# 16-head attention with two heads per pass of the array, maxima and exps over two banks, and an unrolled program

**Profiler page.** The page is one execution under the profiler, slowest core; times in us unless marked ns, Lnnn a source line. Parts: engine busy times, 40 slices in busy tenths (PEclk is TensorE's granted clock), DMA queues, the critical chain, the costliest instruction groups (busy, mean ns, idle before and its releaser), DMA issues. The chain is left out here.

```text
span 1801.4 us, 39931 instructions
## 1 busy us (share of the span) xinstructions
PE 1663.4 (92%) x9512; PEld 726.8 (40%) x9653; DVE 1341.7 (74%) x2803; ACT 1061.4 (59%) x1767; POOL 153.3 (9%) x488
## 2 busy tenths in 40 slices
PE   7999995997777999999999999999999999999976
PEld 3686883445443333333333333333333333332224
DVE  5656556456998899799799889979979988992025
ACT  2221112225663777777777777777777777778961
POOL 0000003002223000000000000000000000000110
PEclk9999997998998999999999999999999999999985
DMA  8531100110000000000000000000000000000000
GB/s 261 191 147 74 73 1 27 32 42 24 23 9 17 0 0 0 1 0 0 0 0 0 0 0 0 0 0 0 0 0 0 0 0 1 0 0 1 0 0 12
DMA packets 31650, 42.22 MB, mean 23 GB/s; under 512 B 4469, under 2 KB 27834, under 8 KB 30714
## 3 DMA queue, kind: packets, MB, share of 16 engines
q1 hardware_dynamic: 31610, 41.69, 6.9%
HBM read 41.16 MB, written 0.52 MB: 23 GB/s over the span
## 5 line engine op out<-in xcount | busy, mean ns | idle before, releaser
L1566 ACT ACTIVATE x_probs<-banks 128x512 f32<-128x512 f32 (+1 forms) x1530 | 847.4, 629 | 283.9 <-PE banks L1457 235.0
L1614 DVE TENSOR_REDUCE x_cmax<-banks 128x401 f32 x1792 | 895.5, 567 | 101.7 <-PE banks L1443 99.9
L1443 PE MATMUL banks<-kT,qa 128*128 (+1 forms) x1792 | 544.2, 335 | 15.9 <-issue 9.5
L1457 PE MATMUL banks<-x_qb,kT 128*128 128x512 bf16 (+1 forms) x1515 | 549.7, 382 | 8.3 <-ACT x_probs L1566 6.3
L1471 PE MATMUL banks<-x_probs,x_vt 128*32 128x512 f32 (+1 forms) x3264 | 436.0, 604 | 1.1 <-ACT x_probs L1566 1.1
L1457 PEld LDWEIGHTS banks<-x_qb,kT 128*128 (+2 forms) x1632 | 154.0, 97 | 468.9 <-issue 314.8
L1443 PEld LDWEIGHTS banks<-kT,qa 128*128 (+1 forms) x1792 | 174.8, 98 | 178.7 <-issue 59.6
L1414 POOL COPY x_vt<-v_nat 128x36 f32 (+1 forms) x408 | 88.1, 217 | 1067.0 <-PE banks L1471 1066.5
L1214 DVE TENSOR_REDUCE cmax<-banks 128x512 f32 (+2 forms) x208 | 129.6, 665 | 13.5 <-PE banks L1058 12.5
L496 ACT ACTIVATE a_pr<-a_ms,a_nmax 128x6404 f32<-128x6404 f32 x8 | 45.1, 5641 | 148.4 <-DVE a_nmax L393 148.4
L326 PE MATMUL banks<-a_pT,a_ctx 128*128 128x128 f32 (+1 forms) x816 | 109.7, 278 | 4.7 <-DVE a_pT L420 4.7
(11 more groups left out here) (234 smaller groups left out, 918.9 us busy)
## 6 DMA issues: line engine op xcount, KB each, us to landing
a_ms<-in_fside_1xSxS_dram SPq DMA_DIRECT2D x6, 3202.0 KB, 10.5
a_ms<-in_fside_1xSxS_dram SPq DMA_DIRECT2D x10, 512.0 KB, 4.5
a_chunk<-in_ctx_dram SPq DMA_DIRECT2D x12, 256.0 KB, 3.8
p_chunk<-in_ctx_dram SPq DMA_DIRECT2D x12, 256.0 KB, 2.8
a_ms<-in_fside_1xSxS_dram SPq DMA_DIRECT2D x1, 1154.0 KB, 5.6
m_w<-in_L_ffn_w_gate_dram SPq DMA_DIRECT2D x16, 64.0 KB, 1.9
m_w<-in_L_ffn_w_up_dram SPq DMA_DIRECT2D x16, 64.0 KB, 2.0
m_w<-in_L_ffn_w_down_dram SPq DMA_DIRECT2D x16, 64.0 KB, 1.9
```

The lines of the kernel that those rows point to most:

```text
L1443: pe.matmul(ps[MAXB + j % MB][:, 0:PN], qa_flat[:, bass.ds(row * P, P)], kT_flat[:, bass.ds((hg * 2 + half) * NK + min(j * PN, NK - PN), PN)],
L1457: pe.matmul(ps[banks[s % len(banks)]][0:rows, :], kT_flat[:, bass.ds((hg * 2 + h // 2) * NK + kt * P, rows)], qb[:, qh, h, :], start=True, ...
L1566: nc.scalar.activation(probs[0:rows, s % PB:s % PB + count, :], big[0:rows, bank:bank + count, :], ACT.Exp).then_inc(probs_ready, count)
L1614: nc.vector.tensor_reduce(cmax[:, bass.ds(row, 1), j:j + 1].rearrange("p r j -> p (r j)"), ps[MAXB + j % MB][:, 0:PN], AX_X, ALU.max).then ...
```

**Old kernel.**

| what | value |
|---|---|
| time, median of 3 runs | 1805.76 us (1805.63 to 1806.13) |
| span of the profiled execution | 1801.4 us, 39931 instructions |
| TensorE matmul busy | 1663.4 us (92%), 9512 instructions |
| VectorE busy | 1341.7 us (74%), 2803 instructions |
| ScalarE busy | 1061.4 us (59%), 1767 instructions |
| GpSimd busy | 153.3 us (9%), 488 instructions |
| maxima (L1614, VectorE) | 895.5 us busy, x1792, 567 ns each |
| exps (L1566, ScalarE) | 847.4 us busy, x1530, 629 ns each |
| pieces for the maxima (L1443, TensorE) | 544.2 us busy |
| scores (L1457, TensorE) | 549.7 us busy |
| weighing (L1471, TensorE) | 436.0 us busy |
| copies of V (L1414, GpSimd) | 88.1 us busy, x408 |

**Computes.**

```python
def _L1_xattn_ref(q, k, v, Wq, bq, Wk, bk, Wv, bv, Wo, bo):
    ...
    H, D = (NUM_HEADS, HEAD_DIM)                      # 16, 8
    qh = (q @ Wq.T + bq).reshape(B, Nq, H, D).transpose(0, 2, 1, 3)
    kh = (k @ Wk.T + bk).reshape(B, Nkv, H, D).transpose(0, 2, 1, 3)
    vh = (v @ Wv.T + bv).reshape(B, Nkv, H, D).transpose(0, 2, 1, 3)
    scale = D ** (-0.5)
    attn = jax.nn.softmax(jnp.einsum('bhqd,bhkd->bhqk', qh, kh) * scale, axis=-1)
    out = jnp.einsum('bhqk,bhkd->bhqd', attn, vh)
    ...
x = x + _L1_xattn_ref(_layernorm(x, axis=-1), ctx_1024, ctx_1024, ...)
```

**Modification.** Scores and pieces are issued as matmuls of 64 rows, one for each half of the array, and the queries are no longer padded (`qb`, `qm` hold two heads in the two halves). A piece is now two matmuls of 494 columns, one head each, into two banks, with one reduction over both banks; a unit has 104 of them, and the pieces run ahead of the unit boundary by four key tiles. In the first seven units the exps go two banks, one bank, two banks, one bank; in the eighth, three banks at a time. The weighing reads the values where they lie, nine columns a head, and the copies by GpSimd are gone. The output copy moves from VectorE to ScalarE and is turned three key tiles into the next unit, and all loops are unrolled.

```diff
-    PIECES = 16
-    PN = -(-NK // PIECES)
...
+    UNITS = G * QH
+    TILES = HG * KT
+    PIECES = 13
+    PN = 494
+    PAIR_ROWS = ROWS // 2
+    PER_UNIT = PAIR_ROWS * PIECES
+    PB = 12
+    LEAD = 4
+    SCB, ACC = 4, 7
+    SB = 3
+    TURN_AT, OUT_AT = 10, 3
+    LAST_TURN = KT - 2
+    assert PIECES * PN >= NK and PN % 2 == 0 and TILES % SB == 0 and TILES % PB == 0
...
-        qb = sb("x_qb", [P, QH, HG, BANK], BF16)
+        qb = sb("x_qb", [P, 2, HG // 2, BANK], BF16)
+        qm = sb("x_qm", [P, 2, HG // 2, BANK], BF16)
-        vt = sb("x_vt", [P, VB, HG, 32])
...
+        def half_of(h):
+            return slice(SLOT * (h % 2), SLOT * (h % 2) + SLOT)
+        def pieces_before(u, kt):
+            beside = KT - LEAD
+            if u == 0:
+                return min(kt * PER_UNIT // beside, PER_UNIT + max(0, kt - beside) * PER_UNIT // KT)
+            at = u * PER_UNIT + (kt + LEAD) * PER_UNIT // KT
+            return min(at, (UNITS - 1) * PER_UNIT)
+        WIDE_BANKS = [0, 1, 2, 4, 5, 6]
+        def score_bank(u, n):
+            return WIDE_BANKS[n % 6] if u == UNITS - 1 else SCB + n % SB
...
-            def fetch(u, hg, kt, slot, rows=P):
...
+            issued = [0]
+            freed = [None]
+            def turn(u, bank, done):
+                for pair in range(HG // 2):
+                    for t in range(QT):
+                        at = (u * QT + t) * HG + 2 * pair
+                        mm = pe.transpose(bank.bitcast(BF16)[:, (pair * QT + t) * P:(pair * QT + t + 1) * P],
+                                          qn[:, at:at + 2, :].rearrange("p h r -> p (h r)"), identb[:, :])
+                mm.then_inc(done, 1)
+            def group_free():
+                k = issued[0]
+                if k >= 2:
+                    pe.wait_ge(piece_maxed, k - 1)
+                return 2 * (k % 2)
+            def piece():
+                k = issued[0]
+                v, r = divmod(k, PER_UNIT)
+                v += 1
+                row, j = divmod(r, PIECES)
+                pair, t = divmod(row, QT)
+                bank = group_free()
+                if r == 0:
+                    pe.wait_ge(qm_kept, v)
+                if freed[0] is not None:
+                    pe.wait_ge(*freed[0])
+                    freed[0] = None
+                at = min(j * PN, NK - PN)
+                for i in range(2):
+                    half = slice(SLOT * i, SLOT * i + SLOT)
+                    mm = pe.matmul(ps[bank + i][:, 0:PN], qm[half, v % 2, pair, t * P:(t + 1) * P],
+                                   kT[half, (v // 2) * 2 + pair, at:at + PN], start=True, stop=True)
+                mm.then_inc(piece_ready, 1)
+                issued[0] = k + 1
+            def pieces_until(k):
+                while issued[0] < k:
+                    piece()
+            def turn_for_maxima(v):
+                bank = group_free()
+                turn(v, ps[bank], qm_turned)
+                freed[0] = (qm_kept, v)
+            def turn_for_scores(v):
+                bank = group_free()
+                pe.wait_ge(max_split, v + 1)
+                turn(v, ps[bank], qb_turned)
+                freed[0] = (qb_kept, v + 1)
+            def turn_output(u):
+                bank = 3 if u >= UNITS - 2 else group_free()
+                if u == UNITS - 1:
+                    pe.wait_ge(o_done, u)
                 pe.wait_ge(oT_kept, u + 1)
                 for t in range(QT):
-                    mm = pe.transpose(ps[ACC][:, t * P:(t + 1) * P], oT[:, t * P:(t + 1) * P], ident[:, :])
+                    mm = pe.transpose(ps[bank][:, t * P:(t + 1) * P], oT[:, t * P:(t + 1) * P], ident[:, :])
                 mm.then_inc(o_turned, 1)
+                freed[0] = (o_done, u + 1)
+            def score(u, n):
+                kt, h = divmod(n, HG)
+                hg = u // QH
+                if u == UNITS - 1:
+                    if n == 0:
+                        pe.wait_ge(piece_maxed, (UNITS - 1) * PER_UNIT)
+                    if n == SB:
+                        pe.wait_ge(probs_ready, u * TILES)
+                    if n >= 6 and n % 3 == 0:
+                        pe.wait_ge(probs_ready, u * TILES + n - 3)
+                elif n % SB == 0:
+                    if u > 0 or n > 0:
+                        pe.wait_ge(probs_ready, u * TILES + n - 1)
+                elif n % SB == 2:
+                    if u > 0 or n > SB:
+                        pe.wait_ge(probs_ready, u * TILES + n - 2)
+                half = half_of(h)
+                rows = tile_rows(kt)
+                pe.matmul(ps[score_bank(u, n)][0:rows, :], kT[half, hg * 2 + h // 2, kt * P:kt * P + rows],
+                          qb[half, u % 2, h // 2, :], start=True, stop=True).then_inc(scores_ready, 1)
+            def weigh(u, kt):
+                hg = u // QH
+                rows = tile_rows(kt)
+                pe.wait_ge(probs_ready, u * TILES + (kt + 1) * HG)
+                if kt == 0:
+                    if u == 0:
+                        pe.wait_ge(acc_zeroed, 1)
+                    else:
+                        pe.wait_ge(oT_kept, u)
+                for h in range(HG):
+                    mm = pe.matmul(ps[ACC][32 * h:32 * h + HD + 1, :], vn[0:rows, kt, hg * HG + h, :],
+                                   probs[0:rows, (kt * HG + h) % PB, :], start=kt == 0, stop=kt == KT - 1,
+                                   skip_group_check=True)
+                mm.then_inc(pv_done, HG)
             pe.wait_ge(max_split, 1)
-            turn_queries(pe, qn, identb, 0, ps[MAXB], qb_turned)
-            turn_queries(pe, qn, identb, 1, ps[MAXB + 2], qa_turned)
-            G = HEADS // HG
-            with pe.Fori(0, G - 1) as hg:
-                unit(hg * QH, 0, hg, hg * QH + 1, hg, hg * QH + 2)
-                unit(hg * QH + 1, 1, hg, hg * QH + 2, hg + 1, hg * QH + 3)
-            unit((G - 1) * QH, 0, G - 1, (G - 1) * QH + 1, G - 1)
-            unit((G - 1) * QH + 1, 1, G - 1, banks=LAST_BANKS)
+            turn(0, ps[0], qb_turned)
+            turn(1, ps[2], qm_turned)
+            pe.wait_ge(qb_kept, 1)
+            for u in range(UNITS):
+                for kt in range(KT):
+                    if kt == 0 and u > 0:
+                        pe.wait_ge(qb_kept, u + 1)
+                    first, last = pieces_before(u, kt), pieces_before(u, kt + 1)
+                    score(u, kt * HG)
+                    score(u, kt * HG + 1)
+                    pieces_until((first + last) // 2)
+                    score(u, kt * HG + 2)
+                    score(u, kt * HG + 3)
+                    pieces_until(last)
+                    if kt > 0:
+                        weigh(u, kt - 1)
+                    elif u > 0:
+                        weigh(u - 1, KT - 1)
+                    if kt == TURN_AT and u + 2 < UNITS:
+                        turn_for_maxima(u + 2)
+                    if kt == OUT_AT and u > 0:
+                        turn_output(u - 1)
+                    if kt == LAST_TURN and u + 1 < UNITS:
+                        turn_for_scores(u + 1)
+            weigh(UNITS - 1, KT - 1)
+            turn_output(UNITS - 1)
         @block.scalar
...
+            def keep_queries(q, bank, done, n, kept):
+                act.wait_ge(done, n)
+                nc.scalar.activation(q, ps[bank].bitcast(BF16).rearrange("p (a q) -> p a q", a=HG // 2),
+                                     ACT.Copy).then_inc(kept, 1)
+            def exp(u, n, count):
+                rows = tile_rows(n // HG)
+                act.wait_ge(scores_ready, u * TILES + n + count)
+                back = u * TILES + n + count - PB
+                if back > 0:
+                    act.wait_ge(pv_done, -(-back // HG) * HG)
+                bank = score_bank(u, n)
+                at = n % PB
+                nc.scalar.activation(probs[0:rows, at:at + count, :], big[0:rows, bank:bank + count, :],
                                      ACT.Exp).then_inc(probs_ready, count)
...
+            def keep_output(u):
+                act.wait_ge(pv_done, (u + 1) * TILES)
+                nc.scalar.activation(oT[:, :], ps[ACC][:, :], ACT.Copy).then_inc(oT_kept, 1)
+            def turned_bank(u, kt):
+                return 2 * (pieces_before(u, kt + 1) % 2)
+            keep_queries(qb[:, 0, :, :], 0, qb_turned, 1, qb_kept)
+            keep_queries(qm[:, 1, :, :], 2, qm_turned, 1, qm_kept)
+            for u in range(UNITS):
+                wide = u == UNITS - 1
+                n = 0
+                while n < TILES:
+                    count = SB - n % SB if wide else 2 if n % SB == 0 else 1
+                    if n // HG == KT - 2:
+                        count = min(count, HG - n % HG)
+                    exp(u, n, count)
+                    n += count
+                    if u > 0 and n - count < 5 <= n:
+                        keep_output(u - 1)
+                    if u + 2 < UNITS and n - count < TURN_AT * HG + 5 <= n:
```

(148 more changed lines are left out.)

5 lines of the change are left out of this document (2 added, 3 removed).

**Outcome.** The edit cost 3.1% of the run time.

The kernel after takes 1861.65 us (median of 4, 1860.47 to 1865.18), the kernel before 1805.7 us (1805.21 to 1806.13): a ratio of 1.0313, 95% interval 1.0299 to 1.0328. It is slower by 56 us. The page of the profiled execution after: its span, busy time by engine, and the groups that answer to maxima, exps, scores, weighing and pieces.

What follows compares the result with a forecast made beforehand. It took TensorE as the bound before and a lockstep of scores, exps and weighing after; seven units saving 8 to 9 us each and the last about 6 make some 70 us: 1735 us, between 1655 and 1790.

Steps and rivals of the forecast that it cites:

- TensorE is the bound before, and 64-row pairs free it: Loaded units: TensorE busy 96.97 of 100 us; if the array's halves overlap, a tile's scores and pieces fall from 1.9 to 1.0 us.
- 33 tiles in 100 us: Loaded unit before the change: 264 weighing matmuls, eight to a key tile, give 3.03 us a tile, 154 us for 51.
- The named way to the other side: Score and piece matmuls: the two halves do not overlap, each tile takes 3.2 us, kernel about 1870 us; slower given 0.09.
- VectorE about 115 us a unit, ScalarE 101 us: Loaded units: 104 maxima of 988 columns at 1.1 us each, exps of two banks and one by turns; no engine much over 115.
- A lockstep of scores, exps and weighing, 8.4 us for three tiles: Loaded units: three score banks and TensorE's program order make waits; twelve scores take 8.4 us, 2.8 us a tile, 144 a unit.
- its saving of 8 to 9 us a unit: Seven loaded units: each was to save about 8 to 9 us, at 144 us a unit after the change.
- Nothing beside these rounds: Loaded units: 144 us was taken from rounds of 2.8 us a tile, with no term for turning queries or unit boundaries.
- The eighth unit gains 6 us from exps of three banks: Last unit, without maxima: taken to run on ScalarE (49.22 of 50 us), so exps of three banks save about 6 us.

**Why the prediction was wrong.**

The prediction was 1735 us, a gain of 70 us; the kernel became 56 us slower, 1861.65 us. The main cause: the change put exps of two and three banks into an order of TensorE in which the weighing stands between the scores that one exp needs, so ScalarE and TensorE wait for each other by turns, and the TensorE time that the change saves becomes waiting. With the place of the weighing in the first seven units alone altered, and all else of the change kept, the kernel took 1704.95 us, 0.9437 of the kernel before.

The forecast was 127 us too low: by about 13 us in each of the seven loaded units (scores, exps, weighing and the next unit's maxima together), some 91 us, and by 36 us in the eighth, which has no maxima beside it. Step by step:

- **TensorE is the bound before, and 64-row pairs free it.** Right. Two scores on the two halves take 0.39 us together, as long as one, and the next matmul follows 0.23 us behind the start of the pair; TensorE's busy share in a loaded unit fell from 97% to 77%. The prediction counted 33 tiles in 100 us and left out the one with four keys, whose matmuls have a row of their own; with it a unit before makes 150 us instead of its 154, and 150.6 was measured. The named way to the other side, halves that don't overlap with the kernel at about 1870 us, came near the measured time for a reason that did not happen.
- **VectorE about 115 us a unit, ScalarE 101 us.** Near: 66 reductions of 988 columns took 76.8 us in 100 us of a loaded unit, 1.16 us each, 121 us for 104. ScalarE was busy 66.86 of 100 us, 104 us a unit with its copies.
- **A lockstep of scores, exps and weighing, 8.4 us for three tiles.** The mechanism was right and the walk too short: twelve scores once around (three key tiles of four scores each) took 8.73 us, 148.4 us for 51 tiles. At 8.4 us they would be 142.8 us (the prediction writes 144), and its saving of 8 to 9 us a unit rests on that. In the kernel before three tiles took 8.81 us (weighing to weighing, 1041.65 to 1050.46), so nearly all that the pairs saved on TensorE became waiting.
- **Nothing beside these rounds.** This step failed, and it turned the loaded units from a small gain into a loss. The prediction had no term for the turning of queries or for the boundary between units. A unit took 155.1 us, 6.7 us over its rounds, against 150.6 us before (under 1 us over its rounds). So each lost 4.5 us instead of saving 8 to 9. The change turns the next queries in the banks of the pieces, and twice a unit TensorE stood 1.7 us until ScalarE had copied them out (20.4 us in all; in the kernel before such waits were about 0.5 us a unit). The three tiles around the first of these, inside the unit, took 10.53 us (weighing to weighing, 927.42 to 937.95) instead of 8.73. Behind the boundary the granted clock falls (below): the first three tiles of a unit took 11.1 us where it was 0.50 over 6 us (1054.57 to 1065.68) and 10.4 us where it was 0.72 (899.60 to 909.97). From this difference the low clock costs 0.9 us at the one kind of boundary and 1.6 us at the other, an estimate.
- **The eighth unit gains 6 us from exps of three banks.** This step failed too, by most for one unit, and it was not walked: ScalarE's busy time was taken as the unit's time, though TensorE was as full there before (50.00 of 50 us). It took 134.4 us against 104.0. The weighing of a tile waits for an exp that reaches into the next tile, and the next three scores stand behind that weighing. With exps of two banks in that unit alone it took 99.8 us and the kernel 1827.88 us. So this unit was 30 us of the loss, and the rest of the change is worth some 4 us in it.
- **Which part of the change loses.** Grouped exps put alone into the kernel before, with its full-height matmuls and loops, took 2011.71 us, 1.1146 of before. Single exps in the loaded units of the changed kernel took 1747.04 us, 0.9684 of before. So the pairs of heads, the wide reductions, the reading of V in place and the unrolling together are a gain, and they were hidden behind the exps; they were not parted from each other. The forecast saw the loop of waits and summed it once around for the loaded units' rounds; it did not do so in the eighth unit, nor where queries are turned.

The Trainium skill ("TensorEngine Tiling (Array Packing)", Performance Considerations, PSUM Bottleneck) warns that tiling speeds up TensorE but not the emptying of PSUM. The trace agrees: the busy time of scores and pieces on TensorE fell by a third, from 1093.9 to 733.5 us, while the exps' and reductions' total went from 1742.9 to 1665.4 us only.

What stays open: no run took the 6.7 us a unit apart, so the shares of the copies of queries and of the low clock are readings of the trace and the rest, some 2 us, has no cause shown. With the weighing in its new place the unit took 132.5 us, 11 us over the 121 us of VectorE's reductions; no run took that rest apart either.

**What to carry to other kernels.**

Before merging the reads of several PSUM banks into one instruction, walk one round of the ring (score, exp, freed bank, next score) in the order in which TensorE issues, with every matmul that stands in between, and walk the places where something else is turned or copied too. Here the saved fixed cost of an instruction was worth less than a pair of banks handed back late: with single exps in the same order a loaded unit took 138.2 us, with pairs and singles by turns 155.1. Put the long matmul whose inputs are ready, here the weighing, at the place where TensorE would wait for a bank anyway, and in front of all the scores that the next exp needs, not between them: 132.5 us. Look whether the group that is emptied at once divides the group that the next stage waits for: in the eighth unit pairs in tiles of four scores kept ScalarE without a wait, threes cost it 24.8 us in 100 (with six banks, so that pairs also had one group more in hand).

**What the runs showed of the hardware that was not expected.**

The granted clock of TensorE fell after each unit boundary of the changed kernel. Windows ahead of and in the low stretch at one boundary (columns: window, its us, busy us of TensorE's matmuls and weight loads, VectorE, ScalarE and GpSimd with counts, granted clock, DMA share, GB/s), and a row from the low stretch:

```profile
1044.00:1053.00 9.00, 6.26 (x52) 1.52 (x44) 5.61 (x6) 5.44 (x8) 0.00 (x0) 0.97 0.00 0
1053.00:1059.00 6.00, 5.38 (x24) 0.79 (x28) 3.57 (x4) 4.13 (x7) 0.00 (x0) 0.50 0.00 0
...
1054.57 1.89 PE L1515 MATMUL banks<-x_probs,v_nat 128*9 128x512 f32 x8
```

For about 6 us the clock stood at 0.50 of full, its lower level of 1.2 GHz, after a stretch in which TensorE was busy 6.26 of 9 us; a row of eight weighing matmuls was 1.89 us long there, against 1.05 us elsewhere. At the first six boundaries such windows of 6 us show 0.50 or 0.72. In the kernel before, where TensorE is busy about 8.0 of the 9 us after a boundary, the clock stayed at 1.00. But the busy share alone doesn't tell the two apart: around the turning of queries in the middle of a unit of the changed kernel TensorE was busy no more, and the clock stayed at 1.00 as well. The first row is of that place, the second of the kernel before:

```profile
928.00:937.00 9.00, 6.07 (x52) 1.47 (x44) 5.78 (x6) 5.62 (x8) 0.00 (x0) 1.00 0.00 0
1033.00:1042.00 9.00, 7.96 (x51) 3.31 (x52) 6.64 (x14) 7.34 (x14) 0.74 (x4) 1.00 0.00 0
```

So a change that opens idle time on TensorE may also be charged slower matmuls just behind it, as at these boundaries; what decides where that happens is not shown here.
